# Chain 24 ticks ahead of its attention, parts written to DRAM at once, stack reads in one burst

## The chip, the cores and the metric

The kernel runs on one core of one Trainium2 chip. The metric is the time of one execution on the device in microseconds (us); the median of several runs counts. The core's engines run side by side, each through its own instructions in their order, and wait for one another on semaphores: TensorE (PE, matmuls into PSUM; PEld is its weight load), VectorE (DVE), ScalarE (ACT), GpSimd (POOL) and SyncE (SP, which here only issues DMAs).

## What is computed

Eight images of 128 channels and 32x32 pixels go through a layer norm over channels, a convolution block with two attention layers, a residual, a second layer norm and a product-key lookup (top 16 of 64 keys on two sides, top 16 of the pair sums, a softmax over them), and a residual. Cut to what the change touches:

```python
def bot_attention(x, qkv_w, rw, rh):              # 4 heads of 16 channels, 1024 positions
    q, k, v = split(conv1x1(x, qkv_w))
    r = (rw + rh).reshape(1, HEADS, HD, hw)
    logits = jnp.einsum('bhdi,bhdj->bhij', q, k + r) * HD ** (-0.5)
    a = jax.nn.softmax(logits, axis=-1)
    return jnp.einsum('bhij,bhdj->bhdi', a, v)
t = cbs(x, cv1_w, cv1_bn, 0)                      # 1x1 conv, batch norm, silu
ys = [t[:, :C], t[:, C:]]
for i in range(2):
    z = cbs(ys[-1], m_cv1_w[i], m_cv1_bn[i], 1)   # 3x3 conv
    z = bot_attention(z, m_qkv_w[i], m_rw[i], m_rh[i])
    ys.append(ys[-1] + silu(bn(conv1x1(z, m_cv2_w[i]))))
return cbs(jnp.concatenate(ys, axis=1), cv2_w, cv2_bn, 0)
```

## The kernel before

There are 16 attentions (two layers, eight images), numbered 0 to 15; `ORDER` interleaves them, so that from 2 on the even ones belong to layer 2 and the odd ones to layer 1 (15 is layer 2). The order of all work is a table of **ticks**. Attention k weighs in ticks `START[k]` to `START[k] + 15`; those 16 ticks are called slot k here, and "tick 8 of slot 10" is `START[10] + 8`.

In a tick of the steady stretch every engine has a share of several things. PE does four score tiles of the next attention's row maxima (`scores`, L1034, two PSUM banks), four shifted score tiles of the present one (`shifted`, L1052) and one weighing (`weigh`, L1062). DVE takes the maximum of each score tile (`row_max`, L862) and between them sorts for the lookup of an earlier image (`piece`). A lookup of 128 pixels has five pieces: 0 and 1 (L803, L809) share a tick, then piece 2 (L814), piece 3 (L823, L829) and piece 4 (L834, L841, L848) have one each; so the ticks 1, 5, 9, 13 of a slot hold pieces 0 and 1, the ticks 0, 4, 8, 12 hold piece 4. PE makes the lookup's scores (`sims`, L991), ACT copies them out (L617). Ticks 8, 9, 10 (and 0, 1, 2 of the next slot) also hold the three steps of a half attention's projection: PE L1071 (denominators), L1077, L1083, each followed by a DVE step (`normalise`: L882, L888, L892).

Besides, a tick can hold one **stage**. All stages share one PSUM bank (`CH`), and a stage is one PE step, then ACT and DVE steps, the DVE step at the start of the next tick:

- the **chain** of attention k (`QKV`): two halves of the 3x3 convolution (20 and 16 records of L1099), two q/k projections (L1109), two v projections (L1116). Before, it stands at ticks `START[k] - 20` to `- 15`, which are the ticks 12 to 15 of slot k-2 and 0, 1 of slot k-1.
- the **open** of an image (`OPEN`, odd k): two means (L1148), variance (L1152), two norms (L1161), two cv1 (L1169, L1170), at `START[k] - 29` to `- 22`: ticks 3, 4, 5, 7, 8, 9, 10 of slot k-2.
- the **close** of an image (`CLOSE`), at ticks 3 to 7 of even slots, not touched.

On PE a tick runs: shifted, score 0, shifted, score 1, then the stage, then the tick's part of projection or maxima rows (L1041, ticks 5 and 13), then shifted, score 2, a lookup piece, shifted, score 3, the weighing. On DVE a tick runs: the stage of the tick before, `row_max` 0, `row_max` 1, a half of the piece, the projection's step, `row_max` 2, `row_max` 3, the other half of the piece (pieces 0 and 1 give a half after each maximum).

q and k are split into three bf16 parts that add up to the float (`parts`: first on ACT L701 with the remainder on POOL L542, second on ACT L668, third on POOL L549). Each part goes to DRAM and comes back in twelve reads into the stacks `Qs` and `Ks`, whose 98 rows the scores contract over. `stack_part` on SP does that part by part: wait for the part, write it (L404), wait for the write to land (L405), issue its reads (L408). The stacks are double buffered, so those of attention k are free when attention k-2 has been weighed for the last time (`pv_done`); the first score of attention k, at `START[k] - 11`, waits for all reads (`stk_done`).

Of the kernel before, what the change touches and what calls it, by code (L numbers as in the profile page):

```python
# [59 lines left out]
def build(nc, x, cv1_w, cv1_bn, cv2_w, cv2_bn, m_cv1_w, m_cv1_bn, m_qkv_w, m_rw, m_rh, m_cv2_w,  # L60
# [6 lines left out]
    with ctx:  # L67
# [207 lines left out]
        STAGE, OPEN_AT, CHAIN_AT, CLOSE_AT = {}, [], [], []  # L275
# [6 lines left out]

        CLOSE = [("close", 0), ("close", 1), ("mean", 0), ("mean", 1), ("var", 0)]
        QKV = [("conv", 0), ("conv", 1), ("qk", 0), ("qk", 1), ("v", 0), ("v", 1)]
        OPEN = [("mean", 0), ("mean", 1), ("var", 0), ("norm", 0), ("norm", 1), ("cv1", 0), ("cv1", 1)]
        for k, (l, b) in enumerate(ORDER):
            s0 = START[k] - {2: 18, 3: 19, ATTENTIONS - 1: 18}.get(k, 20)
# [102 lines left out]
        def _(sp):  # L390
# [3 lines left out]
            def stack_part(k, p):  # L394

                s = k % 2
                sp.wait_ge((a1_ready, a2_ready, a3_ready)[p], 2 * k + 2)
                if k > 0 and p == 0:
                    sp.wait_ge(stk_done, STACK_READS * k)
                    need(sp, pv_done, 16 * (k - 1))  # L400
                if p == 0:
                    sp.dma_start(Qs[s][SPLIT_ROWS:QK_ROWS, :, :].rearrange("p h (k n) -> p (h k) n", n=HALF),
                                 no_shift[:, :].unsqueeze(1).to_broadcast([2, 2 * HEADS, HALF])).then_inc(stk_done, 16)
                sp.dma_start(scratch[p], parts[:, p, :]).then_inc(scr_done, 16)  # L404
                sp.wait_ge(scr_done, 48 * k + 16 * (p + 1))  # L405
# [24 lines left out]
            for tick in TICKS:  # L430
# [7 lines left out]
                for b in range(B):  # L438
                    if tick == OPEN_AT[b] + 8:
                        sp.wait_ge(t_ready, 2 * (b + 1))  # L440
                        sp.dma_start(t_scratch[b], T[:, :]).then_inc(t_moved, 16)
                for k in range(ATTENTIONS):
                    if 4 <= tick - CHAIN_AT[k] < 7:
                        stack_part(k, tick - CHAIN_AT[k] - 4)
# [11 lines left out]
        def _(pool):  # L456
# [131 lines left out]
            for tick in TICKS:  # L588
                if tick - 1 in STAGE:
                    stage(tick - 1, *STAGE[tick - 1])  # L590
                if tick in STAGE and STAGE[tick][:2] == ("chain", "v"):
                    third_part(STAGE[tick][2], STAGE[tick][3])
# [16 lines left out]
        def _(act):  # L609
# [60 lines left out]
            def stage(tick, kind, step, half, n):  # L670
# [6 lines left out]
                if kind == "chain" and step == "v":  # L677
# [5 lines left out]
                    second_part(half, n)  # L683
# [29 lines left out]
            for tick in TICKS:  # L713
# [251 lines left out]
        def _(pe):  # L965
# [118 lines left out]

            def stage(tick, kind, step, half, n):
                rows = slice(HC * half, HC * half + HC)
                if kind == "chain":
                    l, b = ORDER[n]
                if kind == "chain" and step == "conv":
                    if half == 0 and l == 0:  # L1090
                        pe.wait_ge(y0_ready, 2 * (b + 1))
                    if half == 0 and l == 1:
                        pe.wait_ge(y_moved, b + 1)
                        need(pe, vt_ready, 2 * n)
                        need(pe, veps2_ready, closes(tick))
# [8 lines left out]
                if kind == "chain" and step == "qk":  # L1104
                    if half == 0:
                        pe.wait_ge(zt_ready, n + 1)
                    else:
# [127 lines left out]
```

## Time and profile before

| | us |
|---|---|
| runs of the kernel before | 2092.84, 2094.63, 2102.06 (median 2094.63) |
| profiled execution, its own time | 2103.1 |
| its span, first to last instruction | 2101.3 |
| PE busy, DVE busy in the span | 1659.5, 1664.3 |

The profiled execution lies 8.5 us (0.4%) above the median. PE and DVE are busy 79% each, but not in the same places: before the lookups begin (about 600 us) PE is full and DVE waits; from there to about 1640 us DVE is nearly full; the last 230 us are DVE alone. A row of a timeline gives start, length, engine, line, operation, operands, shape, count, and in brackets the idle time of that engine just before with what ended it.

### The profile page before, as it was taken

How to read it: one execution, taken by the hardware profiler on the slowest of the kernel's cores; microseconds unless marked ns; L12 is line 12 of the kernel's file. 1: busy time of each engine (PE TensorE's matmuls, PEld its weight loads, DVE VectorE, ACT ScalarE, POOL GpSimd, SP SyncE). 2: the span in 40 equal slices, each digit the busy share in tenths (PEclk: the TensorE clock that was granted, in tenths of full speed). 3: DMA queues.
4: the chain of work that ended last, by engine and by line, in shares of the span. 5: the costliest groups of instructions: out<-in, count | busy, mean ns of one | idle time of the engine just before them, and what ended most of it. 6: DMA issues, size and time to landing. Idle time of an engine off the chain costs nothing.

```text
span 2101.3 us, 27899 instructions
## 1 busy us (share of the span) xinstructions
PE 1659.5 (79%) x6978; PEld 584.6 (28%) x6978; DVE 1664.3 (79%) x8835; ACT 867.7 (41%) x1595; POOL 565.3 (27%) x1015
## 2 busy tenths in 40 slices
PE   2769998899998888888888887888877866866342
PEld 2422233233332223322233232322222222222111
DVE  3134735566679999989898999899889789899996
ACT  0001652455554545444454445454544352442211
POOL 4010010110212332323241423233232232234443
PEclk9995998799999999999999999999999796975555
DMA  1021120211211101202030202120200020000000
GB/s 41 20 56 30 27 41 26 46 33 54 47 26 51 43 15 22 55 27 41 1 77 16 51 1 46 36 51 21 46 6 26 1 46 6 26 1 10 1 11 10
DMA packets 35514, 62.64 MB, mean 30 GB/s; under 512 B 9652, under 2 KB 10520, under 8 KB 35352
## 3 DMA queue, kind: packets, MB, share of 16 engines
q1 hardware_dynamic: 35352, 60.87, 12.2%
q8 instruction: 55, 0.90, 0.2%
q14 instruction: 107, 0.88, 0.1%
HBM read 39.35 MB, written 20.97 MB: 29 GB/s over the span
## 4 chain that ended last, share of the span: by engine, by line
DVE 45%; PE 40%; issue 5%; ACT 4%; DMA 3%; SPq 2%; POOL 0%; POOLq 0%; ACTq 0%; DVEq 0%
DVE mx L862 13%; DVE simr L809 7%; PE PS L1099 7%; PE PS L1034 6%; PE PS L1052 6%; PE PS L1062 5%; DVE srt L814 5%; DVE srt L803 4%; DVE candr L841 3%; DVE candr L829 3%; DMA part_scratch<-parts 2%; PE PS L991 2%; DVE top L823 2%; DVE top L834 2%; PE PS L1109 1%
## 5 line engine op out<-in xcount | busy, mean ns | idle before, releaser
L862 DVE TENSOR_REDUCE mx<-PS 128x1 f32<-128x512 f32 x1024 | 665.4, 680 | 226.3 <-PE PS L1034 223.7
L653 ACT ACTIVATE P<-PS 128x512 f32<-128x512 f32 x1024 | 567.7, 593 | 384.7 <-PE PS L1052 380.6
L1034 PE MATMUL PS<-Ks,Qs 128*128 128x512 bf16 x1024 | 419.7, 413 | 113.6 <-DVE mx L862 81.8
L1052 PE MATMUL PS<-Qs,Ks 128*128 128x512 bf16 x1024 | 410.0, 407 | 30.3 <-ACT P L653 27.3
L1062 PE MATMUL PS<-P,vt 128*32 128x512 f32 x2048 | 294.3, 649 | 0.0
L991 PE MATMUL PS<-sim_w,TC 128*128 128x512 f32 x256 | 180.3, 794 | 94.9 <-ACT sim L617 94.1
L1052 PEld LDWEIGHTS PS<-Qs,Ks 128*128 128x128 bf16 x1024 | 104.2, 104 | 416.7 <-ACT P L653 260.9
L809 DVE MATCH_REPLACE8 simr<-srt,sim 128x64 f32<-128x64 f32 x1024 | 200.3, 208 | 0.0
L1034 PEld LDWEIGHTS PS<-Ks,Qs 128*128 128x128 bf16 x1024 | 102.2, 101 | 319.2 <-DVE mx L862 229.5
L1099 PE MATMUL PS<-Y,conv_t 65*64 65x512 f32 x576 | 151.9, 679 | 2.1 <-POOL Y L567 2.1
L814 DVE MAX8 srt<-simr 128x8 f32<-128x64 f32 x1024 | 139.2, 209 | 0.0
L803 DVE MAX8 srt<-sim 128x8 f32<-128x64 f32 x1024 | 138.9, 209 | 0.0
L485 POOL TENSOR_TENSOR wts<-wts,rden 128x400 f32<-128x400 f32 x64 | 55.2, 862 | 276.6 <-DVE rden L850 276.6
L542 POOL TENSOR_TENSOR R<-F,parts 128x512 f32<-128x512 f32 x32 | 37.0, 1156 | 343.3 <-ACT parts L701 343.3
L516 POOL TENSOR_TENSOR cand<-shf 128x64 f32<-128x64 f32 (+5 forms) x448 | 117.0, 298 | 5.0
L617 ACT ACTIVATE sim<-PS 128x512 f32<-128x512 f32 x128 | 75.6, 590 | 79.8 <-PE PS L991 79.4
L991 PEld LDWEIGHTS PS<-sim_w,TC 128*128 128x128 f32 x256 | 53.0, 236 | 178.0 <-ACT sim L617 153.3
L841 DVE MATCH_REPLACE8 candr<-top,candr 128x50 f32<-128x50 f32 x512 | 92.8, 194 | 0.0
L829 DVE MATCH_REPLACE8 candr<-top,cand 128x50 f32<-128x50 f32 x512 | 92.8, 194 | 0.0
L809 DVE MATCH_VALUE_LOAD simr<-srt,sim 128x8 f32 x1024 | 82.4, 80 | 0.0
L501 POOL TENSOR_TENSOR wts<-e_all,e_rest 128x400 f32<-128x400 f32 x64 | 66.2, 1035 | 41.9 <-ACT e_rest L631 41.9
L631 ACT ACTIVATE e_all<-cand,rstd 128x400 f32<-128x400 f32 x64 | 39.9, 623 | 81.7 <-DVE candr L841 81.6
(159 smaller groups left out, 1902.1 us busy)
## 6 DMA issues: line engine op xcount, KB each, us to landing
part_scratch<-parts SPq DMA_DIRECT2D x48, 256.0 KB, 3.7
Qs<-part_scratch SPq DMA_DIRECT2D x96, 128.0 KB
Ks<-part_scratch SPq DMA_DIRECT2D x96, 128.0 KB
X<-in_x SPq DMA_DIRECT2D x8, 512.0 KB, 3.6
t_scratch<-T SPq DMA_DIRECT2D x8, 512.0 KB, 2.6
T_res<-t_scratch SPq DMA_DIRECT2D x8, 512.0 KB, 4.0
X_res<-in_x SPq DMA_DIRECT2D x8, 512.0 KB, 4.9
out_dram<-late SPq DMA_DIRECT2D x16, 256.0 KB, 2.0
```

The costliest lines, as they stand in the source:

```text
L653: act.activation(P[:, d % 2, n % HEADS, :], PS[:, ST[n % 2], :], ACT.Exp, scale=float(HD) ** -0.5).then_inc(p_ready, 1)
L803: last = dve.max(srt[:, u % 2, r, 0:8], sim[:, u % 2, r, :])
L809: last = dve.match_replace(simr[:, r, :], srt[:, u % 2, r, 0:8], sim[:, u % 2, r, :], LOW)
L814: last = dve.max(srt[:, u % 2, r, 8:16], simr[:, r, :])
L829: last = dve.match_replace(candr[:, h, :], top8[:, 0, h, :], cand[:, v % 3, h, :], LOW)
L841: last = dve.match_replace(candr2[:, v % 2, h, :], top8[:, 1, h, :], candr[:, h, :], LOW)
L862: dve.tensor_reduce(mx[:, half, it, h, kh:kh + 1], PS[:, MX[n % 2], :], AX.X, ALU.max).then_inc(mx_done, 1)
L991: pe.matmul(PS[:, FFN, :], TC[f % 2][:, 128 * t:128 * t + 128], sim_w[:, half * HALF:(half + 1) * HALF], start=True, stop=True).then_inc(s ...
L1034: pe.matmul(PS[:, MX[n % 2], :], Qs[o % 2][:, h, q0:q0 + 128], Ks[o % 2][:, h, kh * HALF:(kh + 1) * HALF], start=True, stop=True).then_inc ...
L1052: pe.matmul(PS[:, ST[n % 2], :], Ks[s][:, h, 128 * c:128 * c + 128], half_of(Qs[s][:, h, :], half), start=True, stop=True).then_inc(st_rea ...
L1062: last = pe.matmul(PS[32 * h:32 * h + 32, PV, :], vt[s][:, c, h, :], P[:, d % 2, h, :], start=(c == 0), stop=(c == TILES - 1))
L1099: last = pe.matmul(PS[HC * part:HC * part + HC, CH, :], conv_t[:, l, t, :], Y[l][:, 16 * part + dy:16 * part + dy + 16, dx:dx + IMG], star ...
```

## The change

For the attentions 4 to 14 (`early`) the chain starts at `START[k] - 24` in place of `- 20`, its first four steps in a row, so on ticks 8 to 11 of slot k-2; the v steps stand at `START[k] - 15` and `- 14`, ticks 1 and 2 of slot k-1. The open before an early chain moves with it: its seven steps lie 12 to 3 ticks before the chain's first one, that is means and variance on ticks 12, 13, 14 of slot k-3 and norms and cv1 on ticks 0, 3, 4, 5 of slot k-2. The second and third parts keep their place behind the q/k steps (`SPLIT_AT`). SP writes the three parts to DRAM as they come, without waiting between them (`WRITE_AT`), and issues all twelve reads together (`READ_AT`) behind `pv_done` of attention k-2 and the landing of the third write. Since the stages no longer follow one another in one fixed order, PE waits before each stage (but the second convolution half) for whatever read the bank of the stage before (`chain_bank_free`), in place of waits written into each stage. The attentions 0 to 3 and 15 keep their ticks.

```diff
+            early = 4 <= k < ATTENTIONS - 1
+            s0 = START[k] - (24 if early else {2: 18, 3: 19, ATTENTIONS - 1: 18}.get(k, 20))
             if l == 0:
-                OPEN_AT.append(place("open", b, [s0 - n for n in (9, 8, 7, 5, 4, 3, 2)], OPEN))
-            CHAIN_AT.append(place("chain", k, list(range(s0, s0 + 6)), QKV))
+                ticks = [s0 - n for n in ((12, 11, 10, 8, 5, 4, 3) if early else (9, 8, 7, 5, 4, 3, 2))]
+                OPEN_AT.append(place("open", b, ticks, OPEN))
+                OPENED_AT.append(ticks[-1])
+            ticks = [s0, s0 + 1, s0 + 2, s0 + 3] + ([START[k] - 15, START[k] - 14] if early else [s0 + 4, s0 + 5])
+            CHAIN_AT.append(place("chain", k, ticks, QKV))
+            SPLIT_AT[s0 + 4], SPLIT_AT[s0 + 5] = (0, k), (1, k)
+            for p in range(3):
+                WRITE_AT.setdefault(s0 + 4 + p, []).append((k, p))
+                if not early:
+                    READ_AT.setdefault(s0 + 4 + p, []).append((k, p))
+            if early:
+                READ_AT[START[k] - 15] = [(k, p) for p in range(PARTS)]
...
-            def stack_part(k, p):
+            def write_part(k, p):
...
+                sp.wait_ge((a1_ready, a2_ready, a3_ready)[p], 2 * k + 2)
+                sp.dma_start(scratch[p], parts[:, p, :]).then_inc(scr_done, 16)
+            def read_part(k, p, written):
...
                     need(sp, pv_done, 16 * (k - 1))
...
-                sp.wait_ge(scr_done, 48 * k + 16 * (p + 1))
+                sp.wait_ge(scr_done, 16 * (PARTS * k + written))
...
+            def chain_bank_free(tick):
+                if min(STAGE) < tick:
+                    kind, step, half, n = STAGE[max(t for t in STAGE if t < tick)]
...
+                    pe.wait_ge(ready, count)
             def stage(tick, kind, step, half, n):
+                if (step, half) != ("conv", 1):
+                    chain_bank_free(tick)
...
                 if kind == "chain" and step == "v":
-                    if half == 0:
-                        pe.wait_ge(f_ready, 2 * n + 2)
-                    else:
-                        pe.wait_ge(vt_ready, 2 * n + 1)
```

Line numbers of the changed kernel are higher: scores are L1054 there, shifted scores L1072, the convolution L1134, the three projection steps L1091, L1097, L1103, the mean L1166, the maxima rows L1061, the lookup's scores L1011, the SP lines L411 (write), L418 and L423 (reads), L431 (maxima rows).

PE at tick 8 of slot 10 before, from the second pair of shifted and score tile to the third:

```order
L1052 MATMUL PS<-Qs,Ks 128x512
L1034 MATMUL PS<-Ks,Qs 128x512
L1071 MATMUL PS<-den_sel,U 128x4 x4
L1052 MATMUL PS<-Qs,Ks 128x512
L1034 MATMUL PS<-Ks,Qs 128x512
```

and the same place in the changed kernel:

```order
L1072 MATMUL PS<-Qs,Ks 128x512
L1054 MATMUL PS<-Ks,Qs 128x512
L1134 MATMUL PS<-Y,conv_t 64x512 x10
L1091 MATMUL PS<-den_sel,U 128x4 x4
L1072 MATMUL PS<-Qs,Ks 128x512
L1054 MATMUL PS<-Ks,Qs 128x512
```

The first half of the convolution now stands ahead of the denominators, which DVE's projection step in the same tick reads, and ahead of the third score tile.

PE at tick 13 of slot 10 before:

```order
L1052 MATMUL PS<-Qs,Ks 128x512
L1034 MATMUL PS<-Ks,Qs 128x512
L1099 MATMUL PS<-Y,conv_t 64x512 x8
L1041 MATMUL PS<-identb,nparts 8x128 x4
L1052 MATMUL PS<-Qs,Ks 128x512
L1034 MATMUL PS<-Ks,Qs 128x512
L991 MATMUL PS<-sim_w,TC 128x512
```

and in the changed kernel:

```order
L1072 MATMUL PS<-Qs,Ks 128x512
L1054 MATMUL PS<-Ks,Qs 128x512
L1166 MATMUL PS<-X,mean_w 128x512
L1061 MATMUL PS<-identb,nparts 8x128 x4
L1072 MATMUL PS<-Qs,Ks 128x512
L1054 MATMUL PS<-Ks,Qs 128x512
L1011 MATMUL PS<-sim_w,TC 128x512
```

The second half of the convolution has left the tick of the maxima rows; a mean of the next image's open has taken its place.

SP for attention 12 before, from its first write to its last read:

```order
L402 DMA Qs<-no_shift 2x8x512
L404 DMA part_scratch<-parts 128x1024
L408 DMA Qs<-part_scratch 16x4x1024 x3
L408 DMA Ks<-part_scratch 16x4x1024 x3
L404 DMA part_scratch<-parts 128x1024
L408 DMA Qs<-part_scratch 16x4x1024 x2
L408 DMA Ks<-part_scratch 16x4x1024 x2
L404 DMA part_scratch<-parts 128x1024
L408 DMA Qs<-part_scratch 16x4x1024
L408 DMA Ks<-part_scratch 16x4x1024
```

and in the changed kernel:

```order
L411 DMA part_scratch<-parts 128x1024
L431 DMA Qs<-nrows 2x512 x4
L411 DMA part_scratch<-parts 128x1024 x2
L467 DMA out_dram<-late 128x512
L418 DMA Qs<-no_shift 2x8x512
L423 DMA Qs<-part_scratch 16x4x1024 x3
L423 DMA Ks<-part_scratch 16x4x1024 x3
L423 DMA Qs<-part_scratch 16x4x1024 x2
L423 DMA Ks<-part_scratch 16x4x1024 x2
L423 DMA Qs<-part_scratch 16x4x1024
L423 DMA Ks<-part_scratch 16x4x1024
```

The writes stand ahead of and around the maxima rows of attention 11 (`nrows`), and the twelve reads follow one another.

## Rows read from the trace of the kernel before

**Rows 1.** The page: busy time, share of the span, instructions of each engine.
```profile
PE 1659.5 (79%) x6978; PEld 584.6 (28%) x6978; DVE 1664.3 (79%) x8835; ACT 867.7 (41%) x1595; POOL 565.3 (27%) x1015
```
**Rows 2.** Stretches: length, busy PE, PEld, DVE, ACT, POOL, PE clock, DMA share, GB/s.
```profile
434.00:619.00 185.00, 179.83 (x913) 62.16 (x906) 124.37 (x268) 98.64 (x187) 23.08 (x20) 0.99 0.17 38
...
939.10:1164.80 225.70, 193.55 (x858) 68.41 (x857) 205.18 (x1096) 107.68 (x200) 68.02 (x124) 0.92 0.14 34
1164.80:1385.70 220.90, 188.10 (x857) 66.35 (x856) 203.91 (x1095) 107.49 (x200) 68.02 (x124) 0.95 0.14 32
```
**Rows 3.** Waits of DVE in slots 10 and 11: total, times, longest (us).
```profile
DVE mx L862 <- PE PS L1034: 11.1, 13, 2.3
DVE U L888 <- PE PS L1077: 2.0, 1, 2.0
DVE s L892 <- ACT th L664: 1.7, 1, 1.7
DVE rec L882 <- PE PS L1071: 0.6, 1, 0.6
```
**Rows 4.** Score tiles (L1034), 430 to 1640 us: idle (us, times) ended by the stacks.
```profile
  DMA Ks<-part_scratch: 0.8, 2
```
**Rows 5.** The chain of waits: start, length (us), last read of attention 4.
```profile
476.55 3.15 DMA Ks<-part_scratch
```
**Rows 6.** SP's timeline, last read of attention 12's stack.
```profile
1296.46 0.43 SPq L408 DMA_DIRECT2D Ks<-part_scratch  x1
```
**Rows 7.** PE's timeline, first score of attention 12; variance of an open.
```profile
1306.04 0.38 PE L1034 MATMUL PS<-Ks,Qs 128*128 128x512 bf16 x1
...
1309.30 1.95 PE L1152 MATMUL PS<-mean_w,sq 128*128 128x1 f32 x16 [2.45 <-ACT sq L711]
```
**Rows 8.** PE's timeline, projection steps in ticks 8 and 9 of slot 10.
```profile
1223.67 0.97 PE L1071 MATMUL PS<-den_sel,U 128*128 128x4 f32 x8
...
1228.46 1.05 PE L1077 MATMUL PS<-ident,recs 128*128 128x128 f32 x8
```
**Rows 9.** DVE's timeline, projection's first step in tick 8 of slot 10.
```profile
1226.28 0.24 DVE L882 RECIPROCAL rec<-PS 128x16 f32<-128x16 f32 x1
```
**Rows 10.** DVE's timeline, last maximum of tick 8, second projection step (slot 10).
```profile
1227.50 0.68 DVE L862 TENSOR_REDUCE mx<-PS 128x1 f32<-128x512 f32 x1
...
1233.43 0.67 DVE L888 TENSOR_TENSOR U<-U,PS 128x512 f32<-128x512 f32 x1
```
**Rows 11.** PE's timeline, ticks 12 and 13 of slot 10.
```profile
1247.76 4.51 PE L1099 MATMUL PS<-Y,conv_t 65*64 65x512 f32 x20
...
1255.14 3.65 PE L1099 MATMUL PS<-Y,conv_t 65*64 65x512 f32 x16
...
1265.22 1.12 PE L991 MATMUL PS<-sim_w,TC 128*128 128x512 f32 x2 [3.29 <-ACT sim L617]
```
**Rows 12.** DVE's timeline, ticks 12 to 14 of slot 10.
```profile
1252.85 1.29 DVE L862 TENSOR_REDUCE mx<-PS 128x1 f32<-128x512 f32 x2 [1.93 <-PE PS L1034]
...
1266.81 1.29 DVE L862 TENSOR_REDUCE mx<-PS 128x1 f32<-128x512 f32 x2 [1.21 <-PE PS L1034]
```
**Rows 13.** DVE's timeline, ticks 12 and 13 of slot 11.
```profile
1362.55 1.29 DVE L862 TENSOR_REDUCE mx<-PS 128x1 f32<-128x512 f32 x2 [2.27 <-PE PS L1034]
...
1371.67 0.69 DVE L862 TENSOR_REDUCE mx<-PS 128x1 f32<-128x512 f32 x1 [0.77 <-PE PS L1034]
```
**Rows 14.** PE's timeline, tick 9 of slot 11.
```profile
1334.36 1.18 PE L1169 MATMUL PS<-xc,cv_t 128*128 128x512 f32 x2 [1.88 <-DVE xc L937]
...
1337.47 2.08 PE L1077 MATMUL PS<-ident,recs 128*128 128x128 f32 x8
```
**Rows 15.** DVE's timeline, ticks 12 and 13 of slot 4.
```profile
597.92 0.69 DVE L862 TENSOR_REDUCE mx<-PS 128x1 f32<-128x512 f32 x1 [4.12 <-PE PS L1034]
...
605.61 0.69 DVE L862 TENSOR_REDUCE mx<-PS 128x1 f32<-128x512 f32 x1 [1.55 <-PE PS L1034]
```
**Rows 16.** The chain over the whole span: an early half convolution.
```profile
170.44 8.73 PE PS L1099 x20
```

More of the change, by code:

```diff
@@ L438, in _ @@
                 for b in range(B):
-                    if tick == OPEN_AT[b] + 8:
+                    if tick == OPENED_AT[b] + 1:
                         sp.wait_ge(t_ready, 2 * (b + 1))
                         sp.dma_start(t_scratch[b], T[:, :]).then_inc(t_moved, 16)
-                for k in range(ATTENTIONS):
-                    if 4 <= tick - CHAIN_AT[k] < 7:
-                        stack_part(k, tick - CHAIN_AT[k] - 4)
+                for k, p in WRITE_AT.get(tick, ()):
+                    write_part(k, p)
+                    if (k, p) in READ_AT.get(tick, ()):
+                        read_part(k, p, p + 1)
+                for k, p in READ_AT.get(tick, ()):
+                    if (k, p) not in WRITE_AT.get(tick, ()):
+                        read_part(k, p, PARTS)
                 if tick in OUT_AT:
@@ L590, in _ @@
                     stage(tick - 1, *STAGE[tick - 1])
-                if tick in STAGE and STAGE[tick][:2] == ("chain", "v"):
-                    third_part(STAGE[tick][2], STAGE[tick][3])
+                if tick in SPLIT_AT:
+                    third_part(*SPLIT_AT[tick])
                 for q, step in project_at(tick):
@@ L725, in _ @@
                     stage(tick, *STAGE[tick])
+                if tick in SPLIT_AT:
+                    second_part(*SPLIT_AT[tick])
                 for d in attend_at(tick):
@@ L1083, in project @@
                     pe.matmul(PS[0:HC, GEN, :], m2_t[:, ORDER[q // 2][0], :], U[:, :], start=True, stop=True).then_inc(c2_ready, 1)
+            def chain_bank_free(tick):
+                if min(STAGE) < tick:
+                    kind, step, half, n = STAGE[max(t for t in STAGE if t < tick)]
+                    if kind == "chain":
+                        ready, count = {"conv": (zt_ready, n + 1), "qk": (f_ready, 2 * n + half + 1),
+                                        "v": (vt_ready, 2 * n + half + 1)}[step]
+                    elif kind == "close":
+                        ready, count = {"close": (sf_ready, 2 * n + half + 1), "mean": (tc_ready, 2 * n + half + 1),
+                                        "var": (veps2_ready, n + 1)}[step]
+                    else:
+                        ready, count = {"mean": (xc_ready, 2 * n + half + 1), "var": (veps_ready, n + 1),
+                                        "norm": (xn_ready, 2 * n + half + 1), "cv1": (t_ready, 2 * n + half + 1)}[step]
+                    pe.wait_ge(ready, count)
             def stage(tick, kind, step, half, n):
                 rows = slice(HC * half, HC * half + HC)
+                if (step, half) != ("conv", 1):
+                    chain_bank_free(tick)
                 if kind == "chain":
@@ L1104, in stage @@
                 if kind == "chain" and step == "qk":
[L1105 to L1108 removed]
+                    pe.wait_ge(zt_ready, n + 1)
                     pe.matmul(PS[:, CH, :], qk_t[rows, l, :], zt[rows, :], start=True, stop=True).then_inc(qk_ready, 1)
                 if kind == "chain" and step == "v":
[L1111 to L1114 removed]
                     for c in range(4):
@@ L1122, in stage @@
                         pe.wait_ge(y_ready, 2 * (ORDINAL[1, n] + 1))
-                        need(pe, vt_ready, 2 * chains(tick))
-                        need(pe, veps2_ready, n)
-                    else:
-                        pe.wait_ge(sf_ready, 2 * n + 1)
                     pe.matmul(PS[:, CH, :], cv2_a[:, :], half_of(T_res, half), start=True, stop=False)
```

26 lines of the change are left out of this document (4 added, 22 removed).

## The prediction, made before the changed kernel was run

> **What bounds the kernel now.** I read the page's busy times first: PE and DVE are level, 1659.5 and 1664.3 us [rows 1], so the next question is who waits for whom in which stretch. The stretches answer it [rows 2]. In slots 3 and 4 PE is busy 179.8 of 185.0 us: PE sets the time there. In slots 10 and 11 DVE is busy 203.9 of 220.9 us and PE 188.1: DVE sets the time, and what can be gained is its 17 us of idleness. Of these, the table of waits gives 11.1 us to score tiles that PE brings late, 2.0 and 1.7 us to the second and third projection step, 0.6 to the first [rows 3]. So a PE step costs time only as far as DVE has nothing to do while it runs, and a stage moved to another tick is worth the difference of the two covers.
>
> Is the stack, which the change brings forward, waited for at all? Between 430 and 1640 us the score tiles lost 0.8 us to it, in two records [rows 4], both at attention 4, whose last read took 3.15 us from issue to release [rows 5]. Attention 12 shows the rest: last read issued at 1296.46 [rows 6], landed by about 1299.6 with the same 3.15 us, first score at 1306.04 [rows 7], 6.4 us to spare. For attentions 4 to 14 the early stack is worth 0.8 us at most.
>
> **The change part by part.**
>
> **SP.** Three writes without waits between them, one burst of reads: the same DMAs. What SP holds up: the first write now stands ahead of the maxima rows of the attention before, the others behind them. Each waits for a part made in the same tick, so the maxima rows lose about the issue of a write, under 1 us, and have several us to spare. The burst follows the last weighing of attention k-2, so it lands about three ticks ahead of its scores. I take 0, bounds -0.8 and +1.
>
> **The first half of the convolution, tick 12 to tick 8.** On PE it stands between the second and third score tile, 4.51 us [rows 11]. What it costs today is DVE's wait for the third tile in tick 12: 1.93 us in slot 10 [rows 12], 2.27 in slot 11 [rows 13]. In tick 8 the same piece of the lookup covers it, but behind it now stand the denominators, which DVE's reciprocal needs. In slot 10 they start at 1223.67 and take 0.97 [rows 8]; DVE reaches the reciprocal at 1226.28 [rows 9]. With the convolution ahead they end at 1223.67 + 4.51 + 0.97 = 1229.15: DVE idles 2.9 us. In odd slots the place is the same; its bounds are 2.9 and the whole 4.51, I take 3.5, near the row. Removed 1.9 and 2.3, added 2.9 and 3.5: +2.2 for a pair of slots.
>
> **The second half, tick 13 to tick 9.** It takes 3.65 us [rows 11] and now precedes the second projection step's matmul, 1.05 [rows 8]: 4.7 together. In tick 9 DVE works from its last maximum of tick 8 (1227.50) to the step that needs this matmul (1233.43), 5.9 us without a wait [rows 10]. So it is hidden, with about 1 us over; were that cover gone, it would cost up to 3.65. What it costs at tick 13: 0.77 in slot 11 [rows 13]; in even slots it delays ACT, which then copies the lookup's scores late, so that PE waits 3.29 us [rows 11] and DVE 1.21 [rows 12]. Both go: -2.0 a pair. ACT then has a square and a part's copy there, but ahead of its long stretch, not behind it.
>
> **q/k steps, tick 14, 15 to 10, 11.** Small alone (about 1.1 us, a 512-column matmul as in [rows 11]), but in tick 10 the step waits for DVE's first instruction and stands ahead of the third projection step. That chain is 1.1 + 1.1 + a tanh, some 2.8 us, against two maxima and half a piece on DVE, some 2.2: +0.6, and in even slots, where the lookup's gate matmuls follow (2 us), another 0.8. Bounds 0 and 2 a slot; I take 1.4 even, 0.6 odd: +2.0.
>
> **The open moved off ticks 3 to 10 of odd slots.** The cv1 steps leave ticks 9 and 10. Today PE waits 1.88 us there, its matmuls then run at the low clock (the projection's 2.08 instead of 1.05) [rows 14, 8], and DVE waits 2.0 and 1.7 us [rows 3]: -3.7. In their new place: cv1 in tick 4, 2.2 us where a mean of 1.1 stood, +0.7 (bounds 0, 1.1); variance in tick 14 of even slots, 1.95 us behind a wait for the square [rows 7], +1.1 (bounds 0, and 4.4, the row's wait and its length). The means hide behind lookup pieces, as today; so does cv1 in tick 5. +1.8 against -3.7: -1.9.
>
> **v steps one tick later, new bank wait.** The step leaves tick 0 of even slots, where DVE waited 0.6 for the denominators [rows 3]: -0.6. The generic wait names what was read last in the bank; in odd slots the v step now stands behind a norm, whose DVE reader comes at the tick's start, in a tick with two lookup pieces: 0.
>
> **Sum of a steady pair:** +2.2 - 2.0 + 2.0 - 1.9 - 0.6 = -0.3 us. Slots 6 and 7 likewise. Slots 8 and 9 take 225.7 instead of 220.9 us for the same work, at a granted clock of 0.92 instead of 0.95 [rows 2]; the excess lies mostly behind ticks that lose their stage, I take -4.0. Slot 12 has no open behind it and loses its tick 12 and 13 waits: -2.0 (by slot 10's rows, with 2.9 + 1.4 against 1.9 + 1.2 and about as much again at the following v step). Slot 5: -0.6. **Edge:** in slot 4 the lookups begin at tick 13. The convolution's two halves leave ticks where DVE waited 4.12 and 1.55 us [rows 15] for ticks 8 and 9 that have no lookup: 8.2 exposed, 5.7 removed, 2.2 more for a mean and the variance pulled in front of the full stretch, less 2.0 of DVE's own chain steps that fall into idle time: +2.5. Before slot 4 PE is full either way: 0. Total -0.3 - 0.3 - 4.0 - 2.0 - 0.6 + 2.5 = -4.7. Against the profiled execution, 2103.1, that gives 2098.4; the median of the runs is 2094.6, so 2089.9, say **2090**.
>
> **The rivals.**
>
> *Slower, by the clock.* New waits make PE pause 2 to 3 us: before the v step of odd slots, the variance, cv1 in tick 5. In slot 11 a pause of 1.88 us was followed by the low level (1.2 of 2.4 GHz) [rows 14], in slot 10 one of 3.29 us was not [rows 11]. If it falls there, a variance doubles (+2), the v step and the projection behind it double (+1, then +1.3 at the step after): 4.3 a pair, 13 for three pairs. If it still holds at the exposed half convolution, that takes 8.73 instead of 4.51 [rows 16], +4.2 each. From about four of the eight such slots on, the sum is -4.7 + 13 + 17 = +25: 2120. Against it: the ticks ahead of it have no long PE pause. By the Trainium skill, "TensorE: Matmul & The Clock Gate", Part 1, the slow state is the default and activity releases it, so that a stage behind a pause would start slow; slot 11 agrees, slot 10 does not.
>
> *Faster.* In ticks 8 and 12 DVE has the same piece of work; what differs is the denominators and how far PE is ahead. If PE runs further ahead at tick 8, now that odd slots have no norm before it, the exposed half costs what it costs today, 1.9 and 2.3: 1.1 less in each of eight slots, 9 us, so 2081. For it: the open is gone from the ticks before. Against: in even slots nothing ahead of it changes.
>
> *The stack was the bound after all.* By the rows this gives 0.8 us, 2094. The Trainium skill, "DMA: Bandwidth & Descriptors", Anatomy of one DMA, has a fixed cost of about 2 us for each DMA, most of it the receipt of the write; a burst would save two such round trips, an estimate of 4 us an attention, 44 in all. The trace shows long landings, but nobody waits for them.
>
> **How the numbers follow.** Forecast, 2090: chance 0.5. Slower by the clock, 2120 when fully so and anything between otherwise: 0.22. Faster, 2081: 0.23. Stack: 0.05. The measurement of this kernel can tell about 0.5% (10.5 us) from no change, so 2084 to 2105 is "same". Half of the clock's cases are that mild or milder; the forecast's unknown costs (half convolution 2.9 to 4.5, q/k 0 to 2, variance 0 to 4.4) spread it by some 10 us to either side. That gives faster 0.28, same 0.51, slower 0.21. The range leaves out the clock's full price and what lies beyond the faster case: 2072 to 2112.
>
> **What would show it.** Right: in the changed profile DVE waits about 3 us before L882's counterpart in tick 8 of every steady slot and no longer in tick 12; nothing before the second projection step in tick 9; no gap of 1.7 at the third in odd slots; first scores still released by DVE or PE, never by a stack read; DVE's busy time unchanged at 1664. Wrong: waits in tick 9, score tiles released by ACT or DMA, a granted clock below 0.9 in slots 10 and 11, a wait of SP that delays the maxima rows.

## The result: about 21 us slower

| | before | changed |
|---|---|---|
| median of four runs each, us | 2097.25 | 2118.18 |
| lowest and highest | 2092.84, 2102.06 | 2109.27, 2124.82 |
| profiled execution, span | 2103.1, 2101.3 | 2117.18, 2115.4 |

The ratio is 1.0097, with an interval from 1.0051 to 1.0142. Here and below the medians are those of all executions, while the ratios leave out the few that ran over 1.5% above the fastest of the same kernel; the one of e12_before_evac that was profiled is such an execution, and its trace isn't read. The forecast was 2090 with a range up to 2112; the time lies outside it, near the 2120 of the slower rival. The profile after answers [rows 1]:

```profile
PE 1652.5 (78%) x6978; PEld 583.1 (28%) x6978; DVE 1657.7 (78%) x8835; ACT 867.0 (41%) x1595; POOL 562.0 (27%) x1015
```

No engine works longer; the new time is idleness. Where it arises is read from the stretches. Slots 8, 9 and 10, 11 after (columns as in [rows 2]), and as third row the whole changed part, from the start of slot 4 to that of slot 14 by DVE's records:

```profile
953.90:1179.10 225.20, 186.98 (x857) 65.46 (x857) 202.94 (x1096) 107.17 (x200) 67.28 (x124) 0.95 0.15 34
1179.10:1404.40 225.30, 187.08 (x857) 65.56 (x857) 203.01 (x1096) 107.26 (x200) 67.25 (x124) 0.95 0.15 31
...
533.00:1638.60 1105.60, 924.90 (x4203) 320.45 (x4200) 976.74 (x5164) 526.84 (x978) 311.29 (x574) 0.95 0.16 33
```

The same part before:

```profile
534.80:1620.90 1086.10, 925.86 (x4200) 322.94 (x4197) 982.94 (x5165) 528.65 (x981) 317.90 (x577) 0.95 0.14 34
```

It grew by 19.5 us (outside it the changed profile is 5 us shorter), at the same granted clock of 0.95, while DVE's idleness in it (length less busy) went from 103.2 to 128.9; DVE's busy time in it fell by 6.2. Slots 10 and 11 went from 220.9 to 225.3 with DVE busy for nearly as long; slots 8 and 9, which I expected to lose 4, from 225.7 to 225.2. DVE's waits in slots 10 and 11 after, against [rows 3]:

```profile
DVE mx L882 <- PE PS L1054: 11.6, 15, 1.7
DVE rec L902 <- PE PS L1091: 7.2, 2, 3.7
DVE s L912 <- ACT th L683: 1.6, 3, 0.7
DVE U L908 <- PE PS L1097: 0.8, 3, 0.3
```

The reciprocal now loses 7.2 us in place of 0.6. Tick 8 of slot 10, on PE and then on DVE, answers [rows 8, 9]:

```profile
1237.34 4.51 PE L1134 MATMUL PS<-Y,conv_t 65*64 65x512 f32 x20 [0.49 <-DVE veps L944]
1241.78 1.05 PE L1091 MATMUL PS<-den_sel,U 128*128 128x4 f32 x8
```
```profile
1238.39 0.99 DVE L854 MAX8 top<-candr 128x8 f32<-128x50 f32 x8
1242.87 0.26 DVE L902 RECIPROCAL rec<-PS 128x16 f32<-128x16 f32 x1 [3.49 <-PE PS L1091]
```

And tick 8 of slot 11 on DVE:

```profile
1351.04 1.29 DVE L882 TENSOR_REDUCE mx<-PS 128x1 f32<-128x512 f32 x2 [0.73 <-PE PS L1054]
...
1356.96 0.26 DVE L902 RECIPROCAL rec<-PS 128x16 f32<-128x16 f32 x1 [3.72 <-PE PS L1091]
```

This is the mechanism of the forecast, at its place, but larger: 3.5 and 4.45 us in place of 2.9 and 3.5. The following table puts such waits side by side for the runs below. It is worked out from the traces: DVE's idleness in a tick (length less busy, us; a tick starts where DVE has done the work ahead of its first row maximum), as a mean over slots 6, 8, 10, 12 (even) and 7, 9, 11 (odd); "all" is the sum over the 16 ticks. The last two columns are the length of the changed part and its granted clock.

| even slots | 8 | 9 | 10 | 12 | 14 | all | length | clock |
|---|---|---|---|---|---|---|---|---|
| before | 0.30 | 0 | 0.12 | 2.07 | 2.18 | 9.32 | 1086.1 | 0.95 |
| changed | 3.78 | 0.27 | 2.36 | 0.30 | 1.55 | 13.12 | 1105.6 | 0.95 |
| e4_after_swap | 2.74 | 0.20 | 0.57 | 0.34 | 2.92 | 12.34 | 1103.2 | 0.94 |
| e5_after_taps | 1.20 | 2.82 | 2.36 | 0.30 | 1.56 | 13.11 | 1107.6 | 0.95 |
| e9_after_norms | 3.56 | 0.27 | 2.36 | 0.30 | 1.81 | 13.19 | 1106.7 | 0.96 |
| e11_conv_early | 3.87 | 0.27 | 0.23 | 0.14 | 1.06 | 10.84 | 1096.2 | 0.95 |

| odd slots | 1, 2 | 4 | 8 | 9 | 10 | 12 | 13 | all |
|---|---|---|---|---|---|---|---|---|
| before | 0 | 0.14 | 0.21 | 2.46 | 1.67 | 2.45 | 0.93 | 8.61 |
| changed | 1.06 | 2.12 | 4.52 | 0.27 | 0.69 | 0.41 | 0.39 | 9.64 |
| e4_after_swap | 0.30 | 2.48 | 4.39 | 0.20 | 0 | 0.41 | 0.44 | 8.33 |
| e5_after_taps | 1.07 | 2.11 | 1.95 | 2.85 | 0.69 | 0.41 | 0.40 | 9.67 |
| e9_after_norms | 0 | 1.46 | 4.84 | 1.40 | 0.69 | 0.30 | 0.24 | 9.00 |
| e11_conv_early | 0 | 1.46 | 4.52 | 0.27 | 0 | 0.14 | 0 | 8.04 |

### The profile page after: what moved, and what is told of

Its sections match the earlier page's. It is cut to its first block, busy times and chain, and to the rows that moved or that the text cites. A ratio compares the mean times of both kernels' runs of the same rounds, so it can differ in the third digit from the quotient of the medians.

```text
span 2115.4 us, 27972 instructions
## 1 busy us (share of the span) xinstructions
PE 1652.5 (78%) x6978; PEld 583.1 (28%) x6978; DVE 1657.7 (78%) x8835; ACT 867.0 (41%) x1595; POOL 562.0 (27%) x1015
## 4 chain that ended last, share of the span: by engine, by line
DVE 44%; PE 41%; issue 6%; ACT 5%; DMA 2%; SPq 1%; POOL 1%; POOLq 0%; ACTq 0%; DVEq 0%
DVE mx L882 12%; DVE simr L829 7%; PE PS L1134 7%; PE PS L1072 6%; PE PS L1054 6%; PE PS L1082 5%; DVE srt L823 4%; DVE srt L834 4%; DVE candr L849 4%; DVE candr L861 3%; DVE top L843 2%; PE PS L1011 2%; DVE top L854 2%; ACT P L672 2%; DMA part_scratch<-parts 1%
## 5 line engine op out<-in xcount | busy, mean ns | idle before, releaser
L1054 PE MATMUL PS<-Ks,Qs 128*128 128x512 bf16 x1024 | 420.0, 414 | 113.2 <-DVE mx L882 86.7
L1072 PE MATMUL PS<-Qs,Ks 128*128 128x512 bf16 x1024 | 408.5, 405 | 46.8 <-ACT P L672 43.4
L1011 PE MATMUL PS<-sim_w,TC 128*128 128x512 f32 x256 | 176.9, 780 | 93.2 <-ACT sim L636 92.6
L1072 PEld LDWEIGHTS PS<-Qs,Ks 128*128 128x128 bf16 x1024 | 104.4, 104 | 420.8 <-ACT P L672 287.3
L1054 PEld LDWEIGHTS PS<-Ks,Qs 128*128 128x128 bf16 x1024 | 102.0, 101 | 322.7 <-DVE mx L882 240.2
L1134 PE MATMUL PS<-Y,conv_t 65*64 65x512 f32 x576 | 152.3, 680 | 3.6 <-POOL Y L586 2.2
L1011 PEld LDWEIGHTS PS<-sim_w,TC 128*128 128x128 f32 x256 | 51.4, 230 | 175.6 <-ACT sim L636 153.5
L526 POOL TENSOR_TENSOR shf<-srt 128x256 f32<-128x256 f32 x64 | 39.2, 613 | 138.6 <-DVE srt L834 138.6
```

The costliest lines, as they stand in the source:

```text
L1011: pe.matmul(PS[:, FFN, :], TC[f % 2][:, 128 * t:128 * t + 128], sim_w[:, half * HALF:(half + 1) * HALF], start=True, stop=True).then_inc(s ...
L1054: pe.matmul(PS[:, MX[n % 2], :], Qs[o % 2][:, h, q0:q0 + 128], Ks[o % 2][:, h, kh * HALF:(kh + 1) * HALF], start=True, stop=True).then_inc ...
L1072: pe.matmul(PS[:, ST[n % 2], :], Ks[s][:, h, 128 * c:128 * c + 128], half_of(Qs[s][:, h, :], half), start=True, stop=True).then_inc(st_rea ...
L1134: last = pe.matmul(PS[HC * part:HC * part + HC, CH, :], conv_t[:, l, t, :], Y[l][:, 16 * part + dy:16 * part + dy + 16, dx:dx + IMG], star ...
```

## The experiments

Two theories were set against each other. **Exposure**: the stages that moved stand in ticks where DVE has too little work to hide them. **Clock**: the new pauses of PE bring its low clock. A third, that SP's burst or the new bank wait is the cause, was taken first. Each run was compared with the kernel before on the same chip. Executions of one kernel differ by 30 us and more, much of it ahead of slot 4 (which began between 520 and 540 us in the profiles), so the length of the changed part is given beside the ratio; it is that of one execution each, and can be some us off for that reason.

**SP alone** (e1_sp_only), all chains on the ticks of before:

```diff
-            early = 4 <= k < ATTENTIONS - 1
+            early, burst = False, 4 <= k < ATTENTIONS - 1
...
+            if burst:
+                READ_AT[START[k] - 14] = [(k, p) for p in range(PARTS)]
...
```

> Ticks of the kernel before for every chain and open, with SP's part of the change (three writes at once, all twelve reads in one burst two ticks behind the first write) and the generic wait of PE for the stage bank. If the slowdown is made by the ticks alone (either by exposed steps or by the clock), this is the time of before, 2097 within 4. If SP's burst or the generic wait makes it, this is slow as well, toward 2118.

Measured: 2104.01 against 2099.09, ratio 1.0029 (1.0001 to 1.0056). The changed part took 1091.6 us: slots 5 to 7 took 9.4 more than before, slots 8 to 13 2.5 less (ticks summed). The time lies just outside the 4 us allowed and far from 2118, so the ticks make most of the slowdown; whether SP and the bank wait cost nothing or some us is left open (5.5 in the changed part of this execution, up to 12 by the interval). They do not do it through the stack: from slot 4 on no score tile waits for it in the changed trace.

**Only even, only odd chains early** (e2_even_early, e3_odd_early):

```diff
-            early = 4 <= k < ATTENTIONS - 1
+            early = 4 <= k < ATTENTIONS - 1 and k % 2 == 0
```
```diff
+            early = 4 <= k < ATTENTIONS - 1 and k % 2 == 1
...
-                ticks = [s0 - n for n in ((12, 11, 10, 8, 5, 4, 3) if early else (9, 8, 7, 5, 4, 3, 2))]
+                ticks = [s0 - n for n in ((16, 15, 14, 6, 5, 4, 3) if early else (9, 8, 7, 5, 4, 3, 2))]
...
```

> Changed kernel with only the six even chains (4 to 14) at 24 ticks ahead; odd chains and all opens keep the ticks of before. Exposure theory, by the ticks of slots 10 and 11 in the two traces: tick 8 +3.5, tick 10 +2.2, tick 9 +0.3 against tick 12 -1.8, tick 13 -0.9, tick 0 -0.8, so about +2.5 for a chain, 15 for six: near 2112. Clock theory: the ticks whose granted clock newly falls are 1, 4 and 6 of odd slots, which the moved opens make; with the opens left where they were, only the forecast's own terms are left, +0.6 for a chain and the edge: near 2102.

> Changed kernel with only the five odd chains (5 to 13) at 24 ticks ahead; even chains keep the ticks of before. Their opens have to move: means and variance to ticks 8, 9, 10 of even slots, norms to ticks 2, 3, cv1 to ticks 4, 5 of odd slots. Exposure theory: tick 8 +4.0, tick 4 +2.1 against ticks 9, 10, 12, 13 -5.7, about +0.4 for a chain, and 1 to 3 for the means beside the projection in even slots: 5 to 17 in all, 2102 to 2114. Clock theory: the low clock at ticks 4 and 6 stays, 4.3 a chain and more: over 2115, and no gain at ticks 9 and 10.

Measured: 2113.41, ratio 1.0092 (1.0063 to 1.012), and 2121.18, 1.0114 (1.0082 to 1.0145). The even chains cost 14 us without any open being moved: exposure had said 15, the clock about 5. The odd ones came out over 2115, where the clock theory had them, but not by its reason: the gain at ticks 9 and 10 of odd slots, which it denied, came (2.46 to 0.27, 1.67 to 0.68), and the loss is of my own layout: the variance at tick 10 of even slots waited for its square and left DVE 5.69 us idle there. On their own slots the odd chains gained, 109.45 in place of 110.98 us. The halves don't add up for that reason.

**Projection ahead of the stage** (e4_after_swap); the same on the kernel before (e7_before_swap):

```diff
+                for q, step in project_at(tick):
+                    project(q, step)
                 if tick in STAGE:
                     stage(tick, *STAGE[tick])
                 for q in rows_at(tick):
                     max_rows(q)
-                for q, step in project_at(tick):
-                    project(q, step)
```

> Changed kernel, but in every tick PE issues the projection's step ahead of the stage in place of behind it. Exposure theory (what is lost at ticks 8 and 10 is the projection's matmul queued behind the stage): tick 8 falls from 3.5 and 4.2 to the 1.9 and 2.3 that the same half convolution cost at tick 12 before, tick 10 from 2.4 to under 1; 5 us a pair, 25 to 30 in all: 2088 to 2094. Clock theory: the third score tile stands as late as before and the clock falls in the same ticks: at most 8 us, over 2110.

> Kernel before with PE's projection step ahead of the stage in a tick. Ticks 9 and 10 of odd slots, where the projection's matmuls stand behind cv1 and DVE waits 2.46 and 1.67 us, should lose about half of that: 2 us in each of five odd slots, 10 us, 2087 to 2090. After the run in which the same swap on the changed kernel gave back at tick 14 what it won at ticks 8 and 10, the rival is that the low clock comes elsewhere: no change.

Measured: the changed kernel 2120.66, ratio 1.012 (1.0094 to 1.0146): nothing gained, so the expectation from exposure fell. Tick 10 behaved as expected (2.36 to 0.57: the q/k step, which waits for DVE, had held up the third projection step). Tick 8 did not: 2.74 and 4.39 of 3.78 and 4.52 are left though the denominators now come first. DVE there in slot 10:

```profile
1237.51 1.29 DVE L882 TENSOR_REDUCE mx<-PS 128x1 f32<-128x512 f32 x2 [2.67 <-PE PS L1054]
```

The wait has only changed its name, from the denominators to the score tile behind the convolution. PE has no gap in this tick: in the changed kernel it is busy for 9.60 of the 9.66 us of tick 8 of slot 10. An order within the tick gives back about 1 us of that in even slots and 0.1 in odd ones. And tick 14 took back 1.4. On the kernel before, the swap empties tick 9 of odd slots (2.46 to 0), 2.6 us a slot; 2086.69 against 2093.54, ratio 0.998 (0.9948 to 1.0012), changed part 1081.1: a small gain that the medians can't tell from none.

**Two taps and seven in place of five and four** (e5_after_taps on the changed kernel, e6_before_taps on the one before):

```diff
-                    for t in range(5) if half == 0 else range(5, TAPS):
+                    for t in range(2) if half == 0 else range(2, TAPS):
```

> Changed kernel with the convolution's 18 matmul pairs split otherwise over its two ticks: two taps in the first half (tick 8) and seven in the second (tick 9), in place of five and four. Exposure theory: tick 8 lies open to PE at 3.8 us (even) and 4.5 (odd) with five taps, 4.51 us of matmuls; with two taps (1.8 us) it falls by 2.7, and tick 9, which hid 3.65 of PE beside the second projection step with 0.27 of wait, has to hide 6.4 and shows some 1 to 2.5: 2 to 4 us a pair, so 2098 to 2110. Clock theory: ticks 1, 4 and 6 of odd slots, which this does not touch, hold the loss: no gain, 2114 to 2122.

> Kernel before with the same other split, two taps at tick 12 and seven at tick 13, where the lookup has two pieces. Exposure theory: the 2.1 and 2.45 us of tick 12 go, and tick 13 (4.5 to 6 us of lookup) hides most of the rest, 0.5 to 1.5 of new wait: 2 to 3 us a pair less, 2085 to 2092. If what tick 12 loses is not the length of the half convolution but a wait of PE, nothing changes.

Measured: 2121.02, ratio 1.012 (1.0064 to 1.0176), and 2090.1, 0.9982 (0.9945 to 1.0018). In the changed kernel DVE in ticks 8 and 9 of slot 10:

```profile
1237.41 0.26 DVE L902 RECIPROCAL rec<-PS 128x16 f32<-128x16 f32 x1 [0.92 <-PE PS L1091]
1247.50 0.69 DVE L908 TENSOR_TENSOR U<-U,PS 128x512 f32<-128x512 f32 x1 [2.80 <-PE PS L1097]
```

In this slot tick 8 waits 2.57 us less at the reciprocal (3.49 before), and tick 9 waits 2.52 us more (0.28 before). The time is what the clock theory had expected, but the reason is in these two ticks, at a clock of 1.00: every microsecond of the three taps that moved is open in both. Tick 9 hid its half and had nothing over, so that its price lies at the upper end of what exposure had allowed, and nothing is left of the gain. Exposure's 2098 to 2110 fell. On the kernel before, tick 12 went to 0.14 and 0.19, and ticks 13 and 14 took back 1.5 in even and 2.4 in odd slots; the time lies in the 2085 to 2092 expected, but the ratio can't be told from none.

**Norms behind the v steps** (e9_after_norms), the test of the clock:

```diff
-                ticks = [s0 - n for n in ((12, 11, 10, 8, 5, 4, 3) if early else (9, 8, 7, 5, 4, 3, 2))]
+                ticks = [s0 - n for n in ((12, 11, 10, 6, 5, 4, 3) if early else (9, 8, 7, 5, 4, 3, 2))]
...
-            ticks = [s0, s0 + 1, s0 + 2, s0 + 3] + ([START[k] - 15, START[k] - 14] if early else [s0 + 4, s0 + 5])
+            ticks = [s0, s0 + 1, s0 + 2, s0 + 3] + ([START[k] - 16, START[k] - 15] if early else [s0 + 4, s0 + 5])
```

> Changed kernel with v steps one tick earlier (ticks 0 and 1, as before) and the open's two norms on ticks 2 and 3 of odd slots in place of 0 and 3. In the changed kernel the v step behind the norm meets a low clock in tick 1 (0.76), and ticks 4 and 6 follow at 0.73 and 0.63. Clock theory: what these ticks lose is the clock, 4 us a pair and more; with no norm ahead of the v step the clock holds at ticks 1 and 4 and most of the 20 us returns: 2100 to 2106. Exposure theory: tick 4 keeps 1.5 of its 2.1 us (as in the run with only odd chains early, clock 1.00), ticks 1 and 2 give back 1.1; with 0.2 more at tick 0 that is 1.5 for each of five odd slots: 7 us, 2108 to 2114.

Measured: 2117.58, ratio 1.0116 (1.0072 to 1.016). Tick 4 of slot 11 on PE, in the changed kernel and then in this run:

```profile
1322.53 1.10 PE L1183 MATMUL PS<-xc,cv_t 128*128 128x512 f32 x2 [1.73 <-DVE xc L957]
1323.56 1.47 PE L1184 MATMUL PS<-vt,cv_bias 1*128 1x512 f32 x2
...
1327.17 1.94 PE L1082 MATMUL PS<-P,vt 128*32 128x512 f32 x8
```
```profile
1322.05 1.10 PE L1183 MATMUL PS<-xc,cv_t 128*128 128x512 f32 x2 [1.43 <-DVE xc L957]
1323.07 1.12 PE L1184 MATMUL PS<-vt,cv_bias 1*128 1x512 f32 x2
...
1325.91 1.07 PE L1082 MATMUL PS<-P,vt 128*32 128x512 f32 x8
```

The low level (a weighing of 1.94 in place of 1.07) is gone from tick 4, and the wait there falls from 2.12 to 1.46; ticks 1 and 2 lose 1.06. That is the price of the clock and of the v step's place, 1.7 us an odd slot; but the low level now came in part to tick 8 of these slots (0.85 in the mean), and ticks 8 and 9 gave 1.4 back. With the whole changed part at 0.96, above the kernel before, its length did not fall (1106.7). The clock theory, 2100 to 2106, fell; so did my 2108 to 2114.

**Only the convolution early** (e11_conv_early), the other steps of the chain on ticks 14, 15, 0, 1:

```diff
+            ticks = list(range(s0, s0 + 6))
+            if early:
+                ticks[:2] = [START[k] - 24, START[k] - 23]
...
```

> Only the convolution's two halves stand at ticks 8 and 9; q/k and v steps, parts and stack reads are where they were before (ticks 14, 15, 0, 1). The open: means and variance at ticks 11, 12, 13 of even slots, norms 2, 3 and cv1 4, 5 of odd slots. Exposure theory: tick 10 gives back 2.4 (even) and 0.7 (odd), ticks 1 and 2 of odd slots 1.1, ticks 8 and 9 keep 4.1 and 4.8: 4 us a pair less than the changed kernel, 20 in all: 2094 to 2102. Clock theory: no forecast of its own for tick 10; with the low clock at odd ticks 4 and 6 still there, it stays over 2106.

Measured: 2104.84 against 2092.79, ratio 1.0056 (1.003 to 1.0081), between the 2094 to 2102 of exposure and the 2106 of the clock. By the length of the changed part, 1096.2, half of the 19.5 us went with the early q/k steps, the v steps behind a norm and SP's burst, all of which this run leaves out (tick 10: 2.36 to 0.23, 0.69 to 0; ticks 1 and 2: 1.06 to 0); what share the burst has isn't shown. The other half stays with the convolution, whose ticks 8 and 9 kept 4.1 and 4.8 us as expected.

**The half convolutions on the ticks with two pieces** (e8_apart for all early chains, with the opens rearranged; e10_best for the even ones alone, with the projection first):

```diff
+            ticks = list(range(s0, s0 + 6))
+            if early:
+                ticks[0] = START[k] - 23
...
```
```diff
+            ticks = list(range(s0, s0 + 6))
+            if 4 <= k < ATTENTIONS - 1 and l == 1:
+                ticks[0] = START[k] - 23
...
```

> The convolution's halves on the two ticks of a slot that hold two pieces of the lookup, the first at tick 9 (23 ticks ahead of its attention), the second at tick 13 as before; q/k as before; the means of an open at tick 8 of the even slot and 0 of the odd one, variance 1, norms 3 and 5, cv1 6 and 7. Exposure theory: tick 12's 2.1 and 2.45 us go, tick 9 adds 0.3; ticks 9 and 10 of odd slots lose cv1 (3.9), which costs 2 to 3 at ticks 6 and 7; 4 to 5 us a pair less than before: 2075 to 2085. Clock theory: norms and cv1 behind pauses in odd slots make the low clock there as in the changed kernel: 2097 or more.

> Kernel before with PE's projection step ahead of the stage, and with the first half of the convolution of the six even chains at tick 9 (23 ticks ahead) in place of tick 12, everything else on the ticks of before. Exposure theory: 2.6 us an odd slot from the swap, as measured alone; tick 12 of even slots loses 2.1 and tick 9, with two pieces of the lookup, adds 0.3 to 1: 20 us in all, 2074 to 2082. Rival: tick 9 has no room, since the run with halves at 9 and 13 lost 3.9 us there in even slots (a mean stood at tick 8 in that run, and the half convolution waited for its reader): then it gains nothing over the swap alone, 2085 to 2093.

Measured: 2116.27, ratio 1.0101 (1.0054 to 1.0149), and 2100.46, 1.0039 (1.0017 to 1.0062). Neither gain came: the first time lies where the clock theory had it (2097 or more), the second above both its expectations. In e8_apart the half convolution stands behind a mean and waits for its reader. PE in tick 9 of slot 10:

```profile
1232.61 7.20 PE L1135 MATMUL PS<-Y,conv_t 65*64 65x512 f32 x20 [1.87 <-DVE xc L949]
1239.74 2.08 PE L1098 MATMUL PS<-ident,recs 128*128 128x128 f32 x8
```

7.20 in place of 4.51: this is the clock rival's mechanism, an early half convolution at the low level, but the changed kernel has it nowhere: there the first halves of attentions 4 to 14 take 4.51 us each, but one 4.70. In e10_best tick 9 hid the half (0.44), tick 12 lost 1.9, and ticks 10 and 14 took back 2.0. Something else ends tick 14.

**ScalarE's copy ahead of its table loads** (e12_before_evac, with the projection first; e13_after_evac on the changed kernel; e14_best2 as e12 with the split of two and seven taps for layer 2). The trace names a candidate. ACT at tick 13 of slot 10 in the changed kernel, then PE:

```profile
1276.22 0.63 ACT L729 ACTIVATE sq<-xc 128x512 f32<-128x512 f32 x1 [3.06 <-DVE xc L948]
...
1278.82 1.28 ACT L643 ACT_TABLE_LOAD   x1
1280.12 0.54 ACT L643 ACTIVATE hs<-hs 128x400 f32<-128x400 f32 x1
1280.67 1.28 ACT L650 ACT_TABLE_LOAD   x1
...
1283.02 0.57 ACT L636 ACTIVATE sim<-PS 128x512 f32<-128x512 f32 x1
```
```profile
1283.65 2.08 PE L1011 MATMUL PS<-sim_w,TC 128*128 128x512 f32 x2 [3.09 <-ACT sim L636]
```

The convolution has left this tick, and the wait of [rows 11] is still there, 3.09 for 3.29. But a mean stands in its place, and ScalarE now sits idle 3.06 us for the mean's DVE step before its square, where in the kernel before it sat idle for the convolution before its tanh:

```profile
1258.84 0.60 ACT L676 ACTIVATE th<-PS 128x512 f32<-128x512 f32 x1 [3.64 <-PE PS L1099]
```

What is left with no stage on this tick the run with only even chains early shows (e2_even_early, slot 10):

```profile
1273.63 2.07 PE L1011 MATMUL PS<-sim_w,TC 128*128 128x512 f32 x2 [2.26 <-ACT sim L636]
```

In all of its slots 6, 8, 10 and 12 the wait is 2.26 or 2.27 us; so it is in slot 12 of the changed kernel, which has no stage there either. With the convolution it is 3.29 in all four slots of the kernel before. So the convolution makes 1.0 us of this wait, and 2.27 us stay without any stage.

```diff
...
                 for u, p in PIECE_AT.get(tick, ()):
+                    if p == 1 and u + 1 < ALL:
+                        evacuate_sim(u + 1, 0)
+                for u, p in PIECE_AT.get(tick, ()):
                     piece(u, p)
...
```

> Kernel before with the projection step first (as run alone) and, in the ticks with two pieces of a lookup, ScalarE's copy of the first scores ahead of the Gelu and the exponentials. If the table loads and the Gelu make TensorE's 3.29 us wait at tick 13 of even slots, it goes, the low clock at tick 14 with it, and DVE's 2.2 us at tick 14 fall under 1: some 1.5 us in each of seven slots, 10 us less than the swap alone: 2073 to 2083. If the convolution's second half makes it, as the forecast had it, nothing changes: 2085 to 2092.

> Changed kernel with the same reordering on ScalarE alone. Table loads as the cause: the 3.09 us wait at tick 13 of even slots goes though no convolution stands there, DVE's 1.55 us at tick 14 fall to about the variance's own 0.7: 0.9 us in each of seven slots, 2108 to 2114. Stage as the cause: no wait would be left to remove, 2118.

> As the first of these runs, and for layer 2 (the even chains) the convolution is split into two taps at tick 12 and seven at tick 13. Exposure theory: tick 12 loses its 2.1 us and tick 13, which hides up to 8.1 us, adds 0.5; with the copy ahead nothing is given back at tick 14: 1.5 us in each of six slots less than that run, 2064 to 2076. Rival: the longer second half delays ScalarE's tanh and with it the exponentials of tick 14: no gain over that run.

Measured: 2090.52, ratio 0.9976 (0.9944 to 1.0007); 2119.74, 1.0116 (1.0081 to 1.0151); 2089.44, 0.9956 (0.992 to 0.9992). None of the gains expected of a copy on time came: e12 and e13 lie where the convolution, or the stage, as the cause had put them (2085 to 2092, and 2118), e14 lies over its 2064 to 2076. The trace of e13 shows why its time doesn't decide between the causes: the copy is on time, and PE waits as long for the next thing that ACT brings late:

```profile
1294.56 0.39 PE L1075 MATMUL PS<-Qs,Ks 128*128 128x512 bf16 x1 [2.94 <-ACT P L672]
```

So the stretch of loads, Gelu and exponentials on ACT, 4.3 us long, makes most of the wait ahead of tick 14, whichever product stands behind it; the convolution or the mean adds 0.8 to 1.0. Reordering within ACT gains nothing by itself. e14 is the one version whose interval lies below the kernel before, by 0.4% in the middle; how much of it is the swap (0.998 alone), the ratios can't tell.

## Why the prediction was wrong

The forecast's sum was -4.7 us; the changed part measured +19.5. Step by step, a pair of slots by the means of the tables:

- **Stack and SP, 0:** right as to the stack (no wait from slot 4 on); as to SP left open by e1. The Trainium skill, "DMA: Bandwidth & Descriptors", Anatomy of one DMA, whose 2 us are those of a DMA on the GpSimd path, had led to an estimate of 44 us saved on SP's; the median landing of the writes did fall, from 3.7 to 2.1 us, and the time rose.
- **First half of the convolution, +2.2:** right in kind, mis-sized: (3.78 - 0.30) + (4.52 - 0.21) added, (2.07 - 0.30) + (2.45 - 0.41) removed, +4.0. In even slots it begins 0.49 late, since the new bank wait names the reader of the close's variance; in odd slots DVE loses another 0.73 at the first tile. The tick is the dearer place also because PE comes to it with less lead: at tick 12 before, the half convolution began 0.97 us ahead of DVE's first maximum (1247.76, 1248.73), at tick 8 after 0.14 us behind it (1237.34, 1237.20). The faster rival, which had PE further ahead there, fell with that.
- **Second half, -2.0:** the failed step with the plainest reason. It is hidden at tick 9 (0.27), but of the wait that it was to take away at tick 13 of even slots ("both go") only 1.0 of 3.29 us was its own; 2.27 are left with no stage there, behind ScalarE's table loads, Gelu and exponentials, and the mean that took its place brought 0.8 back. What went, with the variance now at tick 14, is 0.5 at odd tick 13 and 0.6 at even tick 14, less the 0.3: about -0.9.
- **q/k steps, +2.0:** +2.9 (2.24 even, 0.69 odd); even over the bound of 2.
- **Open, -1.9:** the gain at odd ticks 9 and 10 came (2.2, and 1.7 before the q/k step). cv1 at tick 4 cost 2.0 where I allowed at most 1.1: it waits 1.73 us for the norm's reader, and the clock falls behind it. The variance, put at +1.1, can't be told from the rest of tick 14, which fell. So the sum, 2.0 less 3.9, came out at -1.9 by luck.
- **v steps and bank wait, -0.6:** -0.4 at tick 0, but +1.06 at odd ticks 1 and 2, where I put 0.
- **Slots 8 and 9, -4.0:** -0.5. Most of their excess was tick 14 of slot 8, with the same table loads (9.07 us long at a clock of 0.52, in slot 10 6.31); it did shrink, to 6.62, and the terms above took its place. Slots 6 and 7, for which I had taken the -0.3 of slots 10 and 11, grew by 7.9 us, those by 4.4; slots 12 and 13, for which I had -2.0, lost about 1.
- **Edge, slot 4, +2.5:** +6.5 (84.6 to 91.1): 6.9 more at ticks 8 and 9, 5.9 less at 12 and 13, and 3.0 at tick 14, where the variance met a clock of 0.57. My own four terms add up to +2.7, not +2.5.
- **The clock rival** came out in time and only in small part in cause. Its price for the v step came at odd tick 1 (+1.06 with tick 2, clock 0.67 to 0.80); its dearest term, 17 us for half convolutions at the low level, did not. The granted clock of the changed part is 0.95 in both kernels, and where it was raised to 0.96 (e9) nothing was gained. Of the 85 executions of the kernel before that ran beside the experiments, the 19 with a granted clock of 0.880 to 0.882 over the whole run took 2087 to 2095 us; the changed kernel took 2109, 2117 and 2119 at 0.880 and 0.881. The low level moved from odd tick 9 to odd ticks 1, 4 and 6. By the Trainium skill, "TensorE: Matmul & The Clock Gate", Part 1, the slow state is the default and activity releases it; the half convolution behind 1.87 us of waiting fits (7.20 us), while the cv1 behind 1.43 us kept the high level (1.10), so that a pause alone does not tell the level here.

The terms add up to 4.8 us of DVE's idleness a pair where I had -0.3. In lengths, slots 4 and 5 grew by 8.9 us and slots 6 to 13 by 10.7. But for the open, whose errors cancelled, every term of the steady pair came out dearer than I had it (first half +1.8, second half +1.1, q/k +0.9, v steps +1.3), so that the misses added up.

## What to carry to other kernels

In a schedule of short ticks with little room to run ahead, work that no longer fits beside the other engine's in a tick costs its full length: 2.57 us of waiting left tick 8 with three taps, and 2.52 came up in tick 9. Add up both engines' rows in the target tick, and see how far ahead the one comes to it, before looking at the order within. A wait that ends on a copy is made by the copying engine's whole queue, not by the nearest large step alone: look at what the engine did in between, and at a place where that step is missing. What a moved step frees can be taken back by the next thing that was late anyway.

## What was not expected of the hardware

A table load on ScalarE took 1.28 us, and the stretch of two of them, a Gelu of 0.54 us and two exponentials held TensorE up for 2.3 us by itself, for 2.9 to 3.3 with a stage on the same tick. The Trainium skill, "ScalarE: Activation LUTs", What ACT_TABLE_LOAD costs, gives 1283 ns for the load, which the row shows, and 1380 ns of drain with it; here the Gelu begins 1.30 us after the load's start, and no drain shows. The clock behind a pause is not the same each time. PE at the end of tick 13 of slot 8 in the kernel before, to be held against the last of [rows 11] from slot 10 of the same execution:

```profile
1038.97 2.07 PE L991 MATMUL PS<-sim_w,TC 128*128 128x512 f32 x2 [3.29 <-ACT sim L617]
```

The pause is 3.29 us in both; the matmuls behind it took 2.07 and 1.12 us, and tick 14 9.07 and 6.31.
